# Eigenvectors of a 120x120 Laplacian: four inverse iterations on the half chains instead of a completed and twisted factorization

**Trace summary.** The page is one execution under the profiler, slowest core; times in us unless marked ns, Lnnn a source line. Parts: engine busy times, 40 slices in busy tenths (PEclk is TensorE's granted clock), DMA queues, the critical chain, the costliest instruction groups (busy, mean ns, idle before and its releaser), DMA issues.

```text
span 544.7 us, 11362 instructions; the slowest of 8 cores (543.1 to 544.7 us)
## 1 busy us (share of the span) xinstructions
PE 399.8 (73%) x2290; PEld 311.0 (57%) x2290; DVE 494.8 (91%) x3311; ACT 341.5 (63%) x1179; POOL 244.8 (45%) x935
## 2 busy tenths in 40 slices
PE   4988888787776655544457675750499999999996
PEld 3766666655544433322346565630368888888873
DVE  5788899999999999999999999999868998988986
ACT  5555556666666666777769873240145787877876
POOL 6565666666656665555564340000001345445342
PEclk9999999999999999999999958555589999999998
DMA  4001001010110000000000000000000001011013
GB/s 84 20 20 36 22 19 38 21 37 21 38 25 16 1 3 2 3 2 3 2 1 1 2 1 2 0 2 1 1 0 1 0 20 37 18 38 38 19 39 90
DMA packets 11340, 9.85 MB, mean 18 GB/s; under 512 B 6427, under 2 KB 7299, under 8 KB 11269
## 3 DMA queue, kind: packets, MB, share of 16 engines
q1 hardware_dynamic: 11269, 9.12, 6.5%
HBM read 5.07 MB, written 3.93 MB: 17 GB/s over the span
## 4 chain that ended last, share of the span: by engine, by line
DVE 50%; PE 35%; issue 6%; ACT 4%; POOL 4%; DMA 0%; DVEq 0%; POOLq 0%; ACTq 0%
PE bank L1591 8%; DVE reflect_cols L431 6%; DVE inv_pivots L674 6%; DVE Qt L678 5%; PE bank L1635 4%; PE bank L1596 4%; PE bank L1598 3%; PE bank L1597 3%; DVE reflect_cols L517 3%; DVE u_norm L431 2%; PE bank L1840 2%; DVE Qt L431 2%; POOL refl L1263 2%; DVE inv_pivots L501 2%; DVE refl L563 2%
## 5 line engine op out<-in xcount | busy, mean ns | idle before, releaser
L1635 PE MATMUL bank<-ident,refl 119*119 119x119 f32 (+58 forms) x118 | 38.9, 329 | 32.3 <-POOL refl L1263 29.6
L1368 ACT ACTIVATE mrow_outer<-bank,refl 118x118 f32<-118x118 f32 (+58 forms) x118 | 36.2, 306 | 36.2 <-PE bank L1616 36.2
L1616 PE MATMUL bank<-ident,refl 118*118 118x118 f32 (+58 forms) x118 | 38.4, 325 | 24.7 <-POOL refl L1253 22.9
L1591 PE MATMUL bank<-refl,reflect_cols 119*119 119x2 f32 (+58 forms) x236 | 42.8, 250 | 16.6 <-DVE reflect_cols L431 10.3
L1591 PEld LDWEIGHTS bank<-refl,reflect_cols 119*119 119x119 f32 (+58 forms) x236 | 32.6, 192 | 37.3 <-DVE reflect_cols L431 37.0
L1257 POOL TENSOR_TENSOR A<-A,urow_outer 118x118 f32<-118x118 f32 (+58 forms) x118 | 35.9, 304 | 30.9 <-ACT urow_outer L1364 30.9
L1375 ACT ACTIVATE reflect_cols<-bank 119x1 f32<-119x1 f32 (+58 forms) x118 | 19.5, 165 | 46.5 <-PE bank L1591 44.6
L1253 POOL TENSOR_TENSOR refl<-refl 118x1 f32<-118x1 f32 (+58 forms) x118 | 21.7, 184 | 47.8 <-DVE refl L563 46.3
L1591 PE MATMUL bank<-refl 119*119 119x6 f32 (+58 forms) x236 | 42.1, 249 | 1.2 <-DVE refl L431 0.2
L1635 PEld LDWEIGHTS bank<-ident,refl 119*119 119x119 f32 (+58 forms) x118 | 17.6, 149 | 42.4 <-POOL refl L1263 42.3
L1387 ACT ACTIVATE refl<-refl,scale_back 118x1 f32<-118x1 f32 (+58 forms) x118 | 34.7, 294 | 10.9
(11 more groups left out here) (442 smaller groups left out, 1543.6 us busy)
## 6 DMA issues: line engine op xcount, KB each, us to landing
x_all<-in_x_dram SPq DMA_DIRECT2D x16, 240.0 KB, 2.9
out_dram<-o SPq DMA_DIRECT2D x15, 240.0 KB, 2.5
w_s<-in_L_gnn_W_dram SPq DMA_DIRECT2D x2, 256.0 KB
row_values<-row_cells SPq DMA_DIRECT2D x29, 3.8 KB, 2.5
b_s<-in_L_gnn_b_dram SPq DMA_DIRECT2D x1, 240.0 KB
out_dram<-o SPq DMA_DIRECT2D x2, 120.0 KB, 2.1
wo_s<-in_L_gnn_wo_w_dram SPq DMA_DIRECT2D x1, 60.0 KB
gwb<-in_L_gnn_g_w_dram SPq DMA_DIRECT2D x1, 60.0 KB
```

The costliest lines, as they stand in the source:

```text
L1368: act.activation(mrow_outer[0:n, 0:n], bank[7][0:n, 0:n], ACT.Copy, scale=refl[0:n, U_HAT, n - 1:n]).then_inc(mrow_outer_ready, 1)
L1591: return te.matmul(dst, lhsT, rhs, start=True, stop=True)
L1616: te.transpose(bank[7][0:n, 0:n], refl[0:n, X_COL, n - 1:n].broadcast_to([n, n]), ident[0:n, 0:n]).then_inc(mrow_done, 1)
L1635: te.transpose(bank[3][0:n, 0:n], refl[0:n, A_COLUMN, n - 2:n - 1].broadcast_to([n, n]), ident[0:n, 0:n]).then_inc(old_diagonal_done, 1)
```

**Old kernel.**

- median of 3 runs: 546.97 us (546.05 to 547.38)
- the profiled execution: 546.46 us
- its span (core 1, the slowest): 544.7 us; all cores 543.1 to 544.7
- busy: PE 73%, DVE 91%, ACT 63%, POOL 45% of the span

**Computes.**

```python
degv = A.sum(axis=0) + A.sum(axis=1) - jnp.diagonal(A)
Ln = dinv[:, None] * (jnp.diag(degv) - A) * dinv[None, :]
_, U = jnp.linalg.eigh(Ln)                      # 120 x 120, the same for all graphs
agg = jnp.einsum('vn,bvd->bnd', U, features)    # features = relu(layernorm(x))
out = jax.nn.relu(agg @ W1 + b1) @ W2 + b2
...                                             # attention block with max-pooling, batch norm: z
return jnp.einsum('nv,bvd->bnd', U, z) + z
```

**Change tried.** The completion of the factorizations, the twisted row, the normalisation of z and both corrections go. Instead the reciprocals of the second sweep are all kept (`inv_rows`, 60 rows, both ends, 14 values); the column that belongs to the eigenvalue is picked with one minimum and one maximum; and an LDL-like factorization that meets at row 60 is applied: a backward scan (`back`), a product with the inverse pivots and forward scans (`forward`), three times, and a last `back`. The top half and the bottom half are separate scans of 59 to 61 elements. z stays unnormalised: `Z_INV_NORM` is multiplied into the last cut's rows, so that `SIGN` carries it. The weights' high parts are made between Newton steps.

```diff
-                        step(dve.reciprocal(inv_pivots[:, s, :], Qt[:, i - 1, s, :]))
+                        step(dve.reciprocal(inv_rows[:, i - 1, s, :], Qt[:, i - 1, s, :]))
...
-                if p == PASSES - 1:
-                    step(dve.tensor_scalar(middle[:, :, :], Qt[:, HALF - 1, :, :], 3e38, -3e38, ALU.min, ALU.max))
                 if p == 0:
                     fold_norms_and_triangle()
-                    unit_ratios(HALF, N)
                 else:
-                    unit_products(HALF, N)
-                    step(dve.tensor_tensor(step_ratio[:, 0:N - 1, 0], Eb[:, 0:N - 1], inv_unit[:, 0:N - 1, 0], op=ALU.mult))
...
+                    step(stt(t7(2), Eb[:, lo_], -1.0, Eb[:, lo_], ALU.mult, ALU.max))
+                    dve.wait_ge(dve_steps, joined)
+                    step(dve.reciprocal(inv_rows[:, HALF - 1, 1, :], inv_pivots[:, 1, :]))
...
-            link(dve.tensor_copy(first_counts[:, :], counts[:, :]))
...
+            link(dve.tensor_scalar(inv_bridge[:, :], bridge[:, :], -1e-30, None, ALU.min))
+            step(dve.reciprocal(inv_bridge[:, :], inv_bridge[:, :]))
...
-            link(dve.tensor_scalar(col(CHOSEN), col(BELOW), 1.0, float(F), ALU.add, ALU.min))
...
-            for i in range(HALF, N):
...
+            link(dve.tensor_scalar(below[:, 1:F], counts[:, 0:F - 1], limits[0:N, :], 2 * PIVOT_CAP, ALU.is_ge, ALU.mult))
+            link(stt(choice[:, :], below[:, 0:F], -PIVOT_CAP, below[:, 1:F + 1], ALU.add, ALU.subtract))
+            rows = inv_rows[:, :, :, :].rearrange(every)
+            link(dve.tensor_tensor(rows, rows, choice[:, :].unsqueeze(1).broadcast_to([N, N, F]), op=ALU.min))
+            link(dve.tensor_reduce(kept[:, :, :].rearrange("p i s -> p (i s)"), rows, AX.X, ALU.max))
+            link(dve.tensor_scalar(capped[:, :, :], kept[:, :, :], PIVOT_CAP, 1.0 / PIVOT_CAP, ALU.is_ge, ALU.mult))
+            link(dve.tensor_tensor(kept[:, 1:HALF, :], kept[:, 1:HALF, :], capped[:, 0:HALF - 1, :], op=ALU.subtract))
...
+            def back(right):
+
+                step(dve.tensor_tensor_scan(out=z[:, TJ][:, ::-1], data0=top_back[:, ::-1], data1=right[:, TJ][:, ::-1], initial=0.0,
+                                            op0=ALU.mult, op1=ALU.add))
+                mark['top'] = here()
+                step(dve.tensor_tensor_scan(out=z[:, B_], data0=bottom_back[:, :], data1=right[:, B_], initial=right[:, J:J + 1],
+                                            op0=ALU.mult, op1=ALU.add))
+                mark['bottom'] = here()
...
+            back(inv_pivot)
...
+            forward(solved[0], square_top, square_bottom)
+            back(solved[0])
+            forward(solved[1], diagonal_top, diagonal_bottom)
+            back(solved[1])
+            forward(solved[0], cut_pivots, cut_diagonals)
+            back(solved[0])
+            mark['z'] = here()
...
+            step(dve.tensor_scalar(cut_rows[:, 5:8:2, 3:4], cut_rows[:, 5:8:2, 3:4], col(Z_INV_NORM), None, ALU.mult))
...
+            keep_low_weight(1, gwT, *gwT2)
+            keep_low_weight(2, phT, *phT2)
             dve.wait_ge(pe_steps, 6)
...
+            dve.wait_ge(raw_kept, 1)
+            dve.wait_ge(pe_steps, 8)
+            step(dve.tensor_tensor(U[:, :], U_raw[:, :], bank[4][0:N, 0:N], op=ALU.mult))
             mark['u'] = here()
```

On ACT the two turns of weights and the end of the queue change (`keep_high` is an ACT copy into the high part):

```diff
+                if i == WEIGHTS_AT:
+                    act.wait_ge(pe_steps, 4)
+                    act.activation(gwT[:, :], bank[3][0:NA, 0:C], ACT.Copy).then_inc(weights_kept, 1)
+                    act.activation(phT[:, :], bank[3][0:NA, C:2 * C], ACT.Copy).then_inc(weights_kept, 1)
...
+            act.wait_ge(z_turned, 1)
+            act.activation(S[:, :], bank[0][0:N, 0:N], ACT.Copy).then_inc(z_kept, 1)
+            act.wait_ge(pe_steps, 6)
+            act.activation(U_raw[:, :], bank[2][0:N, 0:N], ACT.Copy).then_inc(raw_kept, 1)
 
             act.preload_act_table(ACT.Exp)
```

More of the change, by code:

```diff
@@ L198, in spectral_attention_mix @@
         counts = sb("counts", [N, F])
-        middle = sb("middle", [N, 2, F])
         inside = sb("inside", [N, F, N], BF16)
-        piv = sb("piv", [N, N, 2])
-        inv_piv = sb("inv_piv", [N, N, 2])
-        kept_inv = sb("kept_inv", [N, N, 2])
-        q_piv = sb("q_piv", [N, N, 2])
-        cap_back = sb("cap_back", [N, N, 2])
-        choice = sb("choice", [N, F])
-        step_ratio = sb("step_ratio", [N, N, 2])
-        ratios = sb("ratios", [N, N, 2])
-        lamrow = sb("lamrow", [N, N])
-        gap = sb("gap", [N, N])
-        far = sb("far", [N, N])
-        near = sb("near", [N, N])
-        nearhalf = sb("nearhalf", [N, N])
-        gapinv = sb("gapinv", [N, N])
-        tz = sb("tz", [N, N])
-        tzx = sb("tzx", [N, 2, N])
-        TZT = sb("TZT", [N, N])
-        turn = sb("turn", [N, N])
-        S1 = sb("S1", [N, N])
-        TZT1 = sb("TZT1", [N, N])
-        z1 = sb("z1", [N, N])
-        signrow = sb("signrow", [N, N])
-        dlv = sb("dlv", [N, N, 2])
-        hot = sb("hot", [N, N])
-        z_up = sb("z_up", [N, N])
-        z_down = sb("z_down", [N, N])
+        inv_rows = sb("inv_rows", [N, HALF, 2, F])
+        kept = sb("kept", [N, HALF, 2])
+        capped = sb("capped", [N, HALF, 2])
+        inv_bridge = sb("inv_bridge", [N, 1])
+        below = sb("below", [N, F + 1])
+        choice = sb("choice", [N, F])
+        inv_pivot = sb("inv_pivot", [N, N])
+        top_back = sb("top_back", [N, HALF + 1])
+        top_forward = sb("top_forward", [N, HALF + 1])
+        bottom_back = sb("bottom_back", [N, HALF - 1])
+        bottom_forward = sb("bottom_forward", [N, HALF])
+        inv_diagonal = sb("inv_diagonal", [N, N])
+        top_squared = sb("top_squared", [N, HALF + 1 - LEAF])
+        bottom_squared = sb("bottom_squared", [N, HALF - 1 - LEAF])
+        solved = [sb(f"solved{i}", [N, N]) for i in range(2)]
+        U_raw = sb("U_raw", [N, N])
         z = sb("z", [N, N])
@@ L683, in sweep @@
                 dve.wait_ge(dve_steps, there[0])
-                step(dve.reciprocal(inv_pivots[:, 0, :], Qt[:, HALF - 1, 0, :]))
+                step(dve.reciprocal(inv_rows[:, HALF - 1, 0, :], Qt[:, HALF - 1, 0, :]))
                 inverted = here()
@@ L732, in _ @@
-            link(dve.tensor_scalar(choice[:, :], fvec[0:N, :], col(CHOSEN), None, ALU.is_equal))
-            step(ttr(counts[:, :], lam[:, :], choice[:, :], col(LAMBDA)))
-            for s in range(2):
-                step(ttr(middle[:, s, :], middle[:, s, :], choice[:, :], piv[:, HALF - 1, s:s + 1]))
-            settle()
-            step(dve.tensor_scalar(col(MINUS_LAMBDA), col(LAMBDA), -1.0, None, ALU.mult))
-            mark['minus_lambda'] = here()
-            link(dve.tensor_scalar(dlv[:, :, :], DD[:, :, :], col(LAMBDA), None, ALU.subtract))
@@ new lines, in _ @@
+            step(stt(kept[:, HALF - 1, 1:2], capped[:, HALF - 1, 0:1], inv_bridge[:, :], kept[:, HALF - 1, 1:2], ALU.mult, ALU.add))
+            joined = here()
+            J = HALF
+            T, TJ, BJ, B_ = slice(0, J), slice(0, J + 1), slice(J, N), slice(J + 1, N)
+            step(stt(inv_pivot[:, T], kept[:, :, 0], STEP_DOWN, inv_unit[:, T, 0], ALU.mult, ALU.mult))
+            top_inverted = here()
+            dve.wait_ge(dve_steps, joined)
+            step(stt(inv_pivot[:, BJ], kept[:, ::-1, 1], STEP_DOWN, inv_unit[:, T, 1][:, ::-1], ALU.mult, ALU.mult))
@@ L1439, in signs_at, with keep_high @@
                             keep_signs(p, n)
+            def keep_high(whole, high):
+                act.activation(high[:, :], whole[:, :], ACT.Copy).then_inc(weight_high_ready, 1)
             for i in range(BATCH_TURNS):
```

391 lines of the change are left out of this document (132 added, 259 removed).

**Outcome.** The kernel now needs 5.3% less time.

The changed kernel takes **517.95 us** (median of four runs, 517.32 to 518.44) beside 546.75 for the kernel before in the same comparison: a ratio of **0.9473** (95% interval 0.9456 to 0.9489), 28.8 us less. Forecast were 517.0, and 514.0 to 520.0.

A forecast was written before the change was run, and what follows sets the result against it. DVE's long stretch before U was taken as the bound, with the Newton chain and PE's order next. U 29.9 us earlier took 546.46 to 516.56; 0.5 for the median gave 517.0 us, range 514.0 to 520.0.

The forecast's parts named there:

- The sum's largest term: From `upper` after the second sweep to U: 348.03 to 364.96, where the kernel before took 44.43 us.
- to the first scan: DVE after the second `upper`: small operations, a min and a reduction take 6.34 us, first scan at 354.4.
- the solves: DVE from first scan to z: three solves of 1.34, operations beside them and a last pair of scans, 5.0 us.
- the sign columns: DVE from z to the sign: 33 instructions, 17 waiting for a neighbour, 4.55 us, sign at 363.95.
- The new bound: Before U: the Newton chain and PE's order end last, by 0.5 us over DVE's signs.
- Rival 1: DVE stays the bound before U: sign at 366.3, U 1.9 us later, total 518.9; chance 0.17.
- Rival 3: Sweep operations cost more with the larger row buffer: 63 ns eats the gain, 80 ns gives 554.8; chance 0.02.
- move by the same 1.15: End of first sweep: `upper` starts 1.15 us earlier, and second sweep, its signs and the Newton chain shift equally.
- Table load: ACT behind `U_raw`: the load takes 1.28 us, until 365.77, hidden before h1T at 366.23 with 0.48 to spare.
- a drain of 1.38 us: At ACT's table load, by the skill page: h1T would start at 367.1 and the total be 0.9 us higher.
- rival 2: PE's clock around U rises at another time: early 2.4 us less, late 2.4 more; chance 0.20, early 0.13.
- the late case: Behind U: PE's clock rises so much later that as much work again is slow, 2.4 us more, 519.4.

The follow-up runs named there:

- e9_fill: The changed kernel plus matmuls without a reader in PE's waits within the Newton steps; 517.50 us, ratio 0.9462 to the kernel before.
- e11_threefill: The changed kernel with three iterations, counts behind first products, weights behind last signs, passes cut in three, readerless matmuls in PE's waits; 514.65 us, 0.941 of the kernel before.

**Why the prediction was right, and where it wasn't.**

- **The sum's largest term holds.** `upper` to U was worked out as 16.93 and is 16.55; to the first scan 6.34 against 6.33; the solves 5.0 against 4.85; the sign columns 4.55 against 4.41. Scans of 61 took the interpolated 0.28.
- **The new bound is named rightly, and by experiment.** The margin over DVE's signs was put at 0.5 us and measures 0.31. Rival 1 did not come; its sign at 366.3 is also 0.5 later than its own bounds give (z at 361.2 and 4.55 more).
- **Rival 3 is out:** sweep operations cost nothing extra, 217 and 174 ns by the tile view of the changed kernel:
```profile
L668 DVE RECIPROCAL inv_rows<-Qt x236: 179/217/243, 280.8 to 344.6; 120x14 f32<-120x14 f32 x118
L672 DVE TENSOR_TENSOR Qt<-Dl,inv_rows x236: 159/174/206, 281.1 to 344.8; 120x14 f32<-120x14 f32 x118
```
- **A row misread.** "Sign counting lets `upper` start at 350.42": the row of `upper` has no wait in it, and counting was over at 348.83. DVE's own operations ended last there; the prediction's later paragraph has it right.
- **"The second sweep, the signs and with them the whole Newton chain move by the same 1.15": this step failed.** The first sweep got 0.89 shorter on the mean core: on five cores PE's counts held it for 0.8 to 1.0 us, on three DVE was the last and it got 1.5 shorter. X, from which the Newton chain starts, did not move at all (331.0 before and 331.2 now, mean of eight): it hangs on the batch turns, and thus on POOL, which now lost more to DVE's passes, and on PE's clock. Before, the signs held the first Newton step; now they are there almost as soon as X is. PE's wait for them, before (core 1) and now (core 4):
```profile
334.37 0.99 PE L1674 MATMUL bank<-signs,half 120*120 120x28 bf16 x15 [3.22 <-ACT signs L1429]
...
333.75 1.31 PE L1581 MATMUL bank<-signs,half 120*120 120x28 bf16 x15 [1.34 <-ACT signs L1335]
```
X to the end of that step is 2.1 us shorter on the mean core, X to QT 1.9 (32.10 to 30.19). So QT did come 1.72 earlier, but from the start of the first sweep only 0.25 earlier (85.13 to 84.88), where -0.83 was forecast. `upper` on core 4 then waited 2.85 us, about 1.5 of it from the slow batch turn, in a place where the forecast had the sweep and the counts move together.
- **The sum came out in spite of it,** since another 1.47 us appeared in the tridiagonal stage, which was booked at nothing. On core 4 `upper` was at 348.59 against 348.03, `QT` at 363.13 against 362.58, U at 365.14 against 364.96. From the start of the first sweep: it came 1.66 earlier than on the core I forecast from, the two sweeps took 2.22 more than forecast, `upper` to U 0.38 less. Two errors of about 2 us cancelled; that U is off by 0.18 is luck.
- **The spread was not in the forecast.** It took one core as the measure. Of the mean core's 30.75 us the slowest gives back 2: the slow batch turn, which had been covered, reaches U now, and the late rise of the clock behind U adds about 0.9 on the cores that have it, as it did before.
- **Table load.** ACT's rows around it:
```profile
364.73 1.28 ACT L1395 ACT_TABLE_LOAD   x1
366.41 0.36 ACT L1410 ACTIVATE h1T<-bank,b_s 128x120 f32<-128x120 f32 x1 [0.40 <-PE bank L1498]
```
h1T waited for PE, not for ACT, with 0.40 to spare (0.48 forecast, 0.46 by its own times). The estimate by the Trainium skill's "ScalarE: Activation LUTs" had h1T at 367.1; it started at 366.41, so a drain of 1.38 us behind this load isn't in the trace, and the 0.9 us, which the prediction's upper bound of 519.2 counts in, didn't come.
- **Clock (rival 2).** Windows of the changed kernel, core 4:
```profile
365.00:370.00 5.00, 4.44 (x15) 3.50 (x14) 3.47 (x11) 2.23 (x5) 0.00 (x0) 0.50 0.00 0
370.00:375.00 5.00, 4.36 (x16) 2.24 (x15) 3.13 (x6) 2.02 (x4) 1.28 (x1) 0.82 0.02 3
```
It rose 6.7 us after U and not 5 (5.1 to 6.7 on seven cores), and the late case exists: on core 7 it rose 10.5 us after U, and U to the end took 150.79 and not 149.7 to 150.1. Such a core turned up in the kernel before too (core 6, 150.59). Only its price was wrong, about 1 us to either side and not 2.4; PE's work behind U can't be all on the path, as the forecast had it. The Trainium skill's rule ("TensorE: Matmul & The Clock Gate", Part 1), by which sustained work lifts the throttle, fits six cores of e9_fill, and not its cores 2 and 6.

**Open:** why the reflectors run about 1.3 us shorter on every core of the changed kernel. The addresses of their tensors are ruled out; the instruction stream and the added memsets weren't tried. Also open is why the clock rises 4 to 7 us after U on most cores and 10.5 on some, why it is at half in the last batch turn of some cores, and why U to the end took 150.6 to 150.8 on three cores of e11_threefill whose clock had risen after 5.1 to 6.5.
